# A Mamba-and-attention kernel: decay arguments from split cumulative sums, the skip term and the inter-chunk scaling on ScalarE

## The chip, the cores and the metric

The kernel runs on one core of a Trainium2 chip. The metric is the device time of one execution in microseconds (us). It was timed three times: 1801.76, 1801.88 and 1803.28 us, median 1801.88. A further execution was recorded by the hardware profiler.

## What is computed

The input is x of 8 rows by 1024 positions by 256. The reference, cut to the part that the change touches (the state-space block; the attention over the 8 rows of a position, the router and the eight experts follow it):

```python
proj = einsum('bld,pd->blp', rmsnorm(layernorm(x)), in_proj_w)   # z, x_ssm (512 each), B, C (128 each), dt (8)
xh = silu(conv_b + sum_k xp[:, k:k+L, :] * conv_w[:, k])          # causal, 4 taps
dt = softplus(dt_raw + dt_bias); dA = exp(-exp(A_log) * dt); dtx = dt[..., None] * xh
h = h * dA_t[:, :, None, None] + dtx_t[..., None] * B_t[:, :, None, :]
y_t = einsum('bhpn,bhn->bhp', h, C_t)
y = ys + D * xh
y = y * silu(z);  out = residual + einsum('bli,di->bld', y, out_proj_w)
```

There are 8 heads of 64 columns and a state of 128.

## The kernel before

The sequence is cut into 8 chunks of 128 positions and the rows into 4 pairs; a pair of a chunk is a unit, of which there are 32 (r = 0, 1 is the row in the pair). `Schedule` (L55) runs a software pipeline: in pass u the stage with lag g works on unit u - g. Stage A1 (lag 0) normalises x, projects it and convolves; A2 (lag 1) does the state-space step; A3 (lag 2) gates, projects out and normalises; B1 (lag 3) makes Q, K and V; B2 (lag 7) the attention; B3 (lag 8) its output and norm; B4 (lag 9) the router's logits. Each engine has its instructions written out in a fixed order (`body`: PE L594, ScalarE L887, VectorE L1221, GpSimd L1559, SyncE L453), with semaphores between them. The engines don't reorder, so an instruction that waits holds back all behind it on its engine. After the last pass with A2, `drain` bodies finish the B stages; then come sorting by expert and the expert layers.

Within a chunk the state-space step is a masked product. For row r and head h, em[s, t] = exp(cum[t] - cum[s]) times the product of B and C, for s up to t. On PE, `args` (L507) fills both banks of pY: per half an identity-times-`future` matmul in bf16 puts -1e30 where s is after t, and four fp32 matmuls (L514) put cum[t] there, from da (dt times -exp(A_log)) spread over the columns against the triangular `upto`. ScalarE's `decays` (L800) takes the exponential head by head with bias ncum = -cum[s], eight instructions a row. The product of B and C (`bc`, L690) goes through pV and a ScalarE copy into SBUF, and `mask` (L421) multiplies it in, for r=0 on GpSimd, for r=1 on VectorE. `intra` (L521) then adds, per 128 columns, the skip term (xhT times a diagonal of D, L523) and two heads' em times dtx (L525). `inter` (L518) multiplies C with the carried state into pW (r=0) and pV (r=1); VectorE's `between` (L1119) scales it per head with ex and writes y, `within` (L1128) adds intra, `carry` (L1134) updates the state. `taps` (L1147) are the three VectorE steps of the convolution on pX, after ScalarE's copy (L974) and scaling (L977). `biased` (L1140) and ScalarE's `values` (L815) take Q, K and V out of pY (r=0) and pX (r=1); `context` (L1113) sums the weighted values that GpSimd or VectorE made (`weighted`, L414).

PE's order in a full pass: cumulative sums (L609, L610), `summed` (transposes of the context, L537), hT transposes (L617), z (L623), yT transposes (L631), args(0), router (L638), xh transposes (L644), output projection (L649), xn transposes (L654), `attended` (L658), xb transposes (L662), tok (B and dt, L667), args(1), cb (L676), xs (L683), bc (L690), inter(0), intra(0), QKV of r=0 (L705), new_state(0), inter(1), intra(1), new_state(1), QKV of r=1 (L720).

## Time and profile before

| | us |
|---|---|
| median of the three timed runs | 1801.88 |
| the profiled execution's own time | 1804.24 |
| its span in the trace | 1802.5 |
| PE (TensorE matmul) busy | 1564.3 |
| VectorE (DVE) busy | 1339.2 |
| GpSimd (POOL) busy | 1328.5 |
| ScalarE (ACT) busy | 998.9 |

Busy time counts what an engine executes and leaves its waits out. PEld is the weight load, which overlaps PE. An fp32 matmul of the program shows as two records. Groups below name a line of the kernel, the engine, the operation, and out<-in; a bracket after a row is the idle time just before it and what released it.

### The profile page before, as it was taken

What the parts mean: (1) busy time and instruction counts of PE and PEld (TensorE: products, weight loads), DVE (VectorE), ACT (ScalarE), POOL (GpSimd) and SP (SyncE); (2) the same over time, 40 slices, a digit from 0 to 9 for tenths busy, and PEclk for the clock granted to TensorE, in tenths of its full rate; (3) what the DMA queues carried; (4) which work ended last, traced back from release to release, by engine and by line L of the source; (5) the groups of instructions that cost most, each with busy time, mean ns of one, the idle gap of its engine ahead of it and who ended that gap; (6) DMA issues with size and microseconds to landing.
All of it is one profiled execution on the core that took longest, in us unless ns stands there. A gap on an engine that the chain in (4) does not pass through costs nothing. (4 is left out here: it accounts for less than half of the span.)

```text
span 1802.5 us, 30714 instructions
## 1 busy us (share of the span) xinstructions
PE 1564.3 (87%) x8509; PEld 1243.8 (69%) x8510; DVE 1339.2 (74%) x2449; ACT 998.9 (55%) x2116; POOL 1328.5 (74%) x1392
## 2 busy tenths in 40 slices
PE   2899989999999999999999999999879962888881
PEld 1677767777777777777777777777668951666661
DVE  2333448888888888888888888888876837377775
ACT  2466555666666666666666666666522111355553
POOL 3354447888888888888888888888875734477764
PEclk9899999999999999999999999999989975999996
DMA  3000100010001100000001100000010030333331
GB/s 107 13 18 19 35 17 25 24 31 30 29 29 34 51 30 29 29 29 29 29 29 41 46 29 29 29 29 29 24 41 24 23 115 22 94 104 122 123 100 43
DMA packets 55740, 78.19 MB, mean 43 GB/s; under 512 B 6477, under 2 KB 48128, under 8 KB 55296
## 3 DMA queue, kind: packets, MB, share of 16 engines
q1 hardware_dynamic: 46496, 50.17, 8.5%
q0 software_dynamic: 9184, 27.28, 4.9%
q8 instruction: 30, 0.49, 0.1%
q14 instruction: 30, 0.25, 0.0%
HBM read 52.00 MB, written 26.35 MB: 43 GB/s over the span
## 5 line engine op out<-in xcount | busy, mean ns | idle before, releaser
L417 POOL TENSOR_TENSOR spread<-qkv,pr 128x2048 f32<-128x2048 f32 x52 | 235.4, 4527 | 9.8 <-POOL pr L1621 9.3
L425 DVE TENSOR_TENSOR em<-em,bc 128x1024 f32<-128x1024 f32 x32 | 130.6, 4082 | 80.4 <-ACT em L805 80.4
L805 ACT ACTIVATE em<-pY,ncum 128x128 f32<-128x128 f32 x512 | 138.8, 382 | 60.8 <-PE pY L514 60.8
L1151 DVE SCALAR_TENSOR_TENSOR pX<-xs,conv_w,pX 128x256 f32<-128x256 f32 x384 | 159.0, 481 | 15.8 <-ACT pX L977 14.6
L1103 DVE TENSOR_TENSOR spread<-qkv 128x2048 f32 (+1 forms) x64 | 152.7, 2386 | 10.8 <-issue 10.8
L1110 DVE TENSOR_REDUCE sc<-spread 128x128 f32<-128x2048 f32 x64 | 146.4, 2288 | 2.2
L525 PE MATMUL pZ<-dtx,em 128*128 128x64 f32 x1024 | 142.5, 262 | 0.0
L514 PEld LDWEIGHTS pY<-upto,da 128*128 128x128 f32 x1024 | 135.5, 192 | 5.0 <-issue 0.3
L514 PE MATMUL pY<-upto,da 128*128 128x128 f32 x1024 | 135.8, 276 | 0.0
L525 PEld LDWEIGHTS pZ<-dtx,em 128*128 128x128 f32 x1024 | 134.9, 192 | 0.0
L499 PE MATMUL pX<-w_in,xnT 128*128 128x512 f32 x256 | 118.6, 607 | 2.5 <-DVE qkv L1145 2.5
L499 PE MATMUL pZ<-w_out,yT 128*128 128x256 f32 x512 | 118.2, 385 | 1.1 <-ACT yT L844 1.1
L1117 DVE TENSOR_REDUCE cx<-spread 128x256 f32<-128x2048 f32 x52 | 118.3, 2274 | 0.0
L683 PE MATMUL pX<-xnT,w_in 128*128 128x256 f32 x512 | 115.7, 379 | 0.0
L499 PE MATMUL pX<-w_qkv,xbT 128*128 128x512 f32 (+1 forms) x256 | 90.8, 497 | 25.8 <-ACT xhT L1001 25.8
L1600 POOL TENSOR_TENSOR dtx<-xh,dt 128x512 f32<-128x512 f32 x64 | 65.6, 1046 | 63.1 <-ACT xh L926 63.1
L523 PE MATMUL pZ<-skip,xhT 128*128 128x128 f32 x512 | 109.3, 295 | 3.2 <-DVE y L1132 3.2
L683 PEld LDWEIGHTS pX<-xnT,w_in 128*128 128x128 f32 x512 | 97.3, 190 | 13.2
L523 PEld LDWEIGHTS pZ<-skip,xhT 128*128 128x128 f32 x512 | 82.4, 191 | 34.4 <-issue 34.4
L499 PEld LDWEIGHTS pZ<-w_out,yT 128*128 128x128 f32 x512 | 96.5, 193 | 13.7 <-ACT yT L844 1.5
L1613 POOL TENSOR_TENSOR state<-state,ex 128x512 f32 (+1 forms) x64 | 67.7, 1057 | 49.6 <-PE pW L519 35.4
L499 PEld LDWEIGHTS pX<-w_qkv,xbT 128*128 128x128 f32 x256 | 46.2, 189 | 82.7 <-ACT xhT L1001 49.8
(324 smaller groups left out, 4350.1 us busy)
## 6 DMA issues: line engine op xcount, KB each, us to landing
xa<-in_x SPq DMA_DIRECT2D x32, 256.0 KB, 2.8
xr<-in_x SPq DMA_DIRECT2D x32, 256.0 KB, 3.1
rows_d<-x SPq DMA_DIRECT2D x32, 256.0 KB, 2.2
x1r<-rows_d SPq DMA_DIRECT2D x32, 256.0 KB, 3.1
rows_d<-h SPq DMA_DIRECT2D x32, 256.0 KB, 2.2
qkv<-in_w SPq DMA_DIRECT2D x2, 2048.0 KB, 10.2
w_in<-in_w_in SPq DMA_DIRECT2D x1, 1288.0 KB, 5.7
out<-y,idx POOLq DMA_INDIRECT x71, 2.5
```

Source lines behind the costliest of these rows:

```text
L417: engine.tensor_tensor(into[:, r, :, :].rearrange("p (h d) s -> p h d s", d=AD), vals[:, ring_of(p.unit(B2)), :, :].rearrange("p o (h d) s ...
L425: engine.tensor_tensor(em[:, r, :, :], em[:, r, :, :], bc[:, r, :].unsqueeze(1).to_broadcast([P, NH, P]), ALU.mult).then_inc(m_ok[r], 1)
L499: mm = nc.tensor.matmul(out, lhs(k), weights[:, k, start_col:start_col + cols], start=(k == 0), stop=(k == kn - 1))
L514: mm = nc.tensor.matmul(pY[:, half_, i * P:(i + 1) * P], da[:, r, hd:hd + 1].to_broadcast([P, P]), upto[:], start=False, stop=(i == 3), sk ...
L523: nc.tensor.matmul(out[:, b * P:(b + 1) * P], xhT[:, b, r, :], skip[:, b, :], start=True, stop=False, skip_group_check=True)
L525: mm = nc.tensor.matmul(out[:, hd * HD:(hd + 1) * HD], em[:, r, hd, :], dtx[:, r, hd * HD:(hd + 1) * HD], start=False, stop=True, skip_gro ...
L683: mm = nc.tensor.matmul(xT_v[:, b, :, :], w_in[:, k, COL_X + b * P:COL_X + (b + 1) * P], xnT[:, k, :, :], start=(k == 0), stop=(k == KC - 1))
L805: ins = nc.scalar.activation(em[:, r, hd, :], pY[:, hd // 4, (hd % 4) * P:(hd % 4 + 1) * P], ACT.Exp, bias=ncum[:, r, hd:hd + 1])
L1103: v.tensor_tensor(prod[:, r, :, :], qk[:, group_of(p.unit(B2)), DM:2 * DM], qk[:, slot_of(p.unit(B2), r), 0:DM].to_broadcast([P, ROWS, DM] ...
L1110: v.tensor_reduce(sc[:, r, :, :].rearrange("p h s -> p s h"), prod[:, r, :, :].rearrange("p s (h d) -> p s h d", d=AD), AX.X, ALU.add).the ...
L1117: v.tensor_reduce(cx[:, r, :], weigh[:, r, :, :], AX.X, ALU.add).then_inc(cx_ok, 1)
L1151: ins = v.scalar_tensor_tensor(xT_v[:, b, :, :], xs[:, b, :, k:k + P], conv_w[:, b, k:k + 1], xT_v[:, b, :, :], ALU.mult, ALU.add)
```

## The change

- `args` no longer multiplies da in fp32. A new matmul makes the cumulative sum transposed (48 rows: three copies of 16 row-heads by 128 positions) in pV. VectorE splits it into three bf16 parts (`rounded` three times, `rest` twice) in cumT_h. `args` then needs bf16 matmuls alone: the mask, one of 512 columns that subtracts cum[s], and four of 128 columns that add cum[t]. ncum goes, and the exponential is one instruction a row.
- The skip matmuls go. ScalarE's `skipped` writes D times xh into y, eight instructions a row, and `grown` scales pW or pV in place per head, eight a row; `between` becomes a plain add.
- Both masks run on VectorE, with the product of B and C read from pV; the bc matmuls move to the start of the next pass, the copy goes.
- xs comes before tok and cb on PE, in two halves for ScalarE, and args(1) after cb. QKV of r=1 goes to pW and the free half of a pY bank.
- A new stage A0, lag 0, takes the statistics of xa; all other lags rise by one. On SyncE the h store comes first in a pass and the xa load later.
- On GpSimd first_norm moves behind da, which is three times as wide. In the set-up the skip diagonals go and small constants come.

The diff, cut to its core (indentation shortened, unchanged lines mostly left out):

```diff
+CUM = 2 * P
+CUMT = CUM + 32
+PARTS, HEADS = 3, 2 * NH
...
-return self._hold(("tick", per, n), lambda u: u * per + n, per * (max(self.schedule.lags) + self.schedule.units))
+return self._hold(("tick", per, n), lambda u: (u - self.schedule.lags[1]) * per + n, per * (max(self.schedule.lags) + self.schedule.units))
...
-MAIN = Schedule([0, 1, 2, 3, 7, 8, 9], UNITS)
-A1, A2, A3, B1, B2, B3, B4 = MAIN.lags
+MAIN = Schedule([0, 1, 2, 3, 4, 8, 9, 10], UNITS)
+A0, A1, A2, A3, B1, B2, B3, B4 = MAIN.lags
...
@@ pe @@
+    rows = slice(0, PARTS * HEADS)
     for half_ in range(2):
+        first = r * NH + 4 * half_
         nc.tensor.matmul(pY[:, half_, :], ident_h[:], future[:].unsqueeze(1).to_broadcast([P, 4, P]),
+        nc.tensor.matmul(pY[:, half_, :], cumT_h[rows, :], less_of[rows, first:first + 4].unsqueeze(2).to_broadcast([PARTS * HEADS, 4, P]),
+                         start=False, stop=False, skip_group_check=True)
         for i in range(4):
-            hd = 4 * half_ + i
-            mm = nc.tensor.matmul(pY[:, half_, i * P:(i + 1) * P], da[:, r, hd:hd + 1].to_broadcast([P, P]),
-                                  upto[:], start=False, stop=(i == 3), skip_group_check=True)
+            mm = nc.tensor.matmul(pY[:, half_, i * P:(i + 1) * P], head_of[rows, first + i:first + i + 1].to_broadcast([PARTS * HEADS, P]),
+                                  cumT_h[rows, :], start=False, stop=(i == 3), skip_group_check=True)
     return mm
...
-        nc.tensor.matmul(out[:, b * P:(b + 1) * P], xhT[:, b, r, :], skip[:, b, :], start=True, stop=False, skip_group_check=True)
         for hd in (2 * b, 2 * b + 1):
-                                  dtx[:, r, hd * HD:(hd + 1) * HD], start=False, stop=True, skip_group_check=True)
+                                  dtx[:, r, hd * HD:(hd + 1) * HD], start=True, stop=True)
...
+        pe.wait_ge(cbT_sb, p.now(A2))
+        pe.wait_ge(yin_ok, p.prev(A2, 2))
+        for r in range(2):
+            mm = nc.tensor.matmul(pV[:, r * P:(r + 1) * P], cb_new[:, 1, r, :], cb_new[:, 0, r, :], start=True, stop=True)
+        mm.then_inc(bc_ps, 1)
         pe.wait_ge(da_ok, p.now(A2))
-        bank_free(pe, p, (yin_ok, p.prev(A2, 2)), (bc_sb, p.prev(A1)))
-        rhs = da[:, :, :].rearrange("p r h -> p (r h)")
-        nc.tensor.matmul(pV[:, 0:16], upto[:], rhs, start=True, stop=True)
-        nc.tensor.matmul(pV[:, 16:32], ones[:], rhs, start=True, stop=True).then_inc(cum_ps, 1)
+        rhs = da[:, 0, :, :].rearrange("p r h -> p (r h)")
+        nc.tensor.matmul(pV[:, CUM:CUM + 16], upto[:], rhs, start=True, stop=True)
+        nc.tensor.matmul(pV[:, CUM + 16:CUM + 32], ones[:], rhs, start=True, stop=True)
+        nc.tensor.matmul(pV[0:PARTS * HEADS, CUMT:CUMT + P], da[:, :, :, :].rearrange("p a r h -> p (a r h)"), upto[:],
+                         start=True, stop=True).then_inc(cum_ps, 1)
...
+        pe.wait_ge(parts, p.now(A2, SPLIT))
...
+        bank_free(pe, p, (xh_sb, p.now(A2)), (xhT_ok, p.prev(A1)))
+        for b in range(XB):
+            for k in range(KC):
+                mm = nc.tensor.matmul(xT_v[:, b, :, :], w_in[:, k, COL_X + b * P:COL_X + (b + 1) * P],
+                                      xnT[:, k, :, :], start=(k == 0), stop=(k == KC - 1))
+            if b % 2:
+                mm.then_inc(xs_ps, 1)
...
+    if p.runs(A2):
+        bank_free(pe, p, (xbT_sb, p.now(B1)), (xnT_sb, p.now(A1)), (exp_ok, p.prev(A2, 2, 1)))
+        args(p, 1).then_inc(arg_ps, 1)
...
+        bank_free(pe, p, (yin_ok, p.prev(A2, 2, 1)), (cbT_sb, p.now(A1)), (lg_sb, p.now(B4)), (qkv_sb, p.prev(B1, 2)))
+        project(pW[:, :], lambda k: xbT[:, k, 1, :], w_qkv, KC, 0, 2 * DM)
+        pe.wait_ge(v_sb, p.prev(B1, 2, 1))
+        project(pY[:, 1, DM:2 * DM], lambda k: xbT[:, k, 1, :], w_qkv, KC, 2 * DM, DM).then_inc(qkv_ps, 1)
...
@@ act @@
-    for hd in range(NH):
-        ins = nc.scalar.activation(em[:, r, hd, :], pY[:, hd // 4, (hd % 4) * P:(hd % 4 + 1) * P], ACT.Exp,
-                                   bias=ncum[:, r, hd:hd + 1])
-    return ins
+    return nc.scalar.activation(em[:, r, :, :].rearrange("p h t -> p (h t)"), pY[:, :, :].rearrange("p a t -> p (a t)"), ACT.Exp)
...
+def grown(p, r, bank):
+    act.wait_ge(inter_ps, p.prev(A2, 2, r + 1))
+    act.wait_ge(ex_ok, p.now(A2))
+    for hd in range(NH):
+        ins = nc.scalar.activation(bank[:, hd * HD:(hd + 1) * HD], bank[:, hd * HD:(hd + 1) * HD], ACT.Copy, scale=ex[:, 1, r, hd:hd + 1])
+    ins.then_inc(inex_ok, 1)
+def skipped(p, r):
+    act.wait_ge(xh_sb, p.now(A2))
+    for hd in range(NH):
+        ins = nc.scalar.activation(y[:, r, hd * HD:(hd + 1) * HD], xh[:, r, hd * HD:(hd + 1) * HD], ACT.Copy, scale=d_skip[:, hd:hd + 1])
+    ins.then_inc(skip_ok, 1)
...
+    if p.runs(A2):
+        act.wait_ge(yT_ps, p.now(A3))
+        skipped(p, 0)
+    if p.runs(A1):
+        act.wait_ge(conv, p.prev(A1, CONV))
+        act.wait_ge(halo_out, p.prev(A1))
+        for n in range(2):
+            act.wait_ge(xs_ps, p.prev(A1, 2, n + 1))
+            copy(xs[:, 2 * n:2 * n + 2, :, TAPS - 1:], xT_v[:, 2 * n:2 * n + 2, :, :]).then_inc(xs_sb, 1)
+            act.wait_ge(xs_sb, p.prev(A1, 2, n + 1))
+            for b in (2 * n, 2 * n + 1):
+                ins = nc.scalar.activation(xT_v[:, b, :, :], xT_v[:, b, :, :], ACT.Identity,
+                                           bias=conv_b[:, b:b + 1], scale=conv_w[:, b, TAPS - 1:TAPS])
+            ins.then_inc(conv, 1)
     if p.runs(A1):
-    if p.runs(A2):
-        decays(p, 1).then_inc(exp_ok, 1)
     if p.runs(A1):
         copy(cb_new[:, 0:2, :, :], pW[:, :].rearrange(t4, c=2, r=2)).then_inc(cbT_sb, 1)
+    if p.runs(A2):
+        decays(p, 1).then_inc(exp_ok, 1)
+        grown(p, 0, pW)
+        skipped(p, 1)
     if p.runs(A1):
         nc.scalar.activation(dt_e[:], dt_in[:], ACT.Exp).then_inc(soft, 1)
-        act.wait_ge(xs_ps, p.now(A1))
-        act.wait_ge(conv, p.prev(A1, TAPS))
-        act.wait_ge(halo_out, p.prev(A1))
-        copy(xs[:, :, :, TAPS - 1:], xT_v).then_inc(xs_sb, 1)
-        act.wait_ge(xs_sb, p.now(A1))
-        for b in range(XB):
-            ins = nc.scalar.activation(xT_v[:, b, :, :], xT_v[:, b, :, :], ACT.Identity,
-                                       bias=conv_b[:, b:b + 1], scale=conv_w[:, b, TAPS - 1:TAPS])
-        ins.then_inc(conv, 1)
-    if p.runs(A3):
-        act.wait_ge(ln_c, p.now(A3, LNM))
-        norm_rows(s1, s1, nm_c, rs_c).then_inc(s1n_ok, 1)
-    if p.runs(A1):
-        act.wait_ge(bc_ps, p.now(A1))
-        act.wait_ge(m_ok[0], p.now(A2))
-        act.wait_ge(m_ok[1], p.now(A2))
-        copy(bc[:], pV[:, 0:2 * P].rearrange("p (r t) -> p r t", r=2)).then_inc(bc_sb, 1)
-    if p.runs(B1):
-        values(p, 0, pY[:, :, :])
-    if p.runs(B3):
-        act.wait_ge(ln_f, p.now(B3, LNM))
-        norm_rows(s2, s2, nm_f, rs_f).then_inc(s2n_ok, 1)
     if p.runs(A1):
-        act.wait_ge(conv, p.now(A1, TAPS))
-        act.wait_ge(intra_ps, p.now(A2, 2))
+    if p.runs(B1):
+        values(p, 0, pY[:, 1, 0:DM])
+    if p.runs(A2):
+        grown(p, 1, pV)
+    if p.runs(A1):
+        act.wait_ge(conv, p.now(A1, CONV))
         nc.scalar.activation(xhT[:], xT_v, ACT.Silu).then_inc(xhT_ok, 1)
+    if p.runs(A3):
+        act.wait_ge(ln_c, p.now(A3, LNM))
+        norm_rows(s1, s1, nm_c, rs_c).then_inc(s1n_ok, 1)
+    if p.runs(B3):
+        act.wait_ge(ln_f, p.now(B3, LNM))
+        norm_rows(s2, s2, nm_f, rs_f).then_inc(s2n_ok, 1)
     if p.runs(B1):
-        values(p, 1, pX[:, :, :])
+        values(p, 1, pY[:, 1, DM:2 * DM])
...
@@ dve @@
+def mask(p, r):
+    dve.wait_ge(exp_ok, p.prev(A2, 2, r + 1))
+    dve.wait_ge(bc_ps, p.now(A2))
+    v.tensor_tensor(em[:, r, :, :], em[:, r, :, :], pV[:, r * P:(r + 1) * P].unsqueeze(1).to_broadcast([P, NH, P]),
+                    ALU.mult).then_inc(m_ok[r], 1)
+split = slice(0, PARTS * HEADS)
+cum_rows = pV[split, CUMT:CUMT + P]
+def rounded(p, n, source):
+    if n > 0:
+        dve.wait_ge(parts, p.prev(A2, SPLIT, 2 * n))
+    v.tensor_copy(cumT_h[split, :], source).then_inc(parts, 1)
+def rest(p, n, source):
+    dve.wait_ge(parts, p.prev(A2, SPLIT, 2 * n + 1))
+    v.scalar_tensor_tensor(cumT[split, :], cumT_h[split, :], later[split, n:n + 1], source, ALU.mult, ALU.add).then_inc(parts, 1)
 def between(p, r, bank):
-    dve.wait_ge(inter_ps, p.prev(A2, 2, r + 1))
-    dve.wait_ge(ex_ok, p.now(A2))
-    dve.wait_ge(yT_ps, p.now(A3))
-    yr = y[:, r, :].rearrange("p (h d) -> p h d", h=NH)
-    v.tensor_tensor(yr, bank.rearrange("p (h d) -> p h d", h=NH), ex[:, 1, r, :].unsqueeze(2).to_broadcast([P, NH, HD]),
-                    ALU.mult).then_inc(yin_ok, 1)
+    dve.wait_ge(inex_ok, p.prev(A2, 2, r + 1))
+    dve.wait_ge(skip_ok, p.prev(A2, 2, r + 1))
+    v.tensor_tensor(y[:, r, :], bank, y[:, r, :], ALU.add).then_inc(yin_ok, 1)
...
-        v.tensor_copy(sm[:, 1:3, :, :].rearrange("p a r h -> p (a r h)"), pV[:, 0:32]).then_inc(decay, 1)
+        v.tensor_copy(sm[:, 1:3, :, :].rearrange("p a r h -> p (a r h)"), pV[:, CUM:CUM + 32]).then_inc(decay, 1)
+        dve.wait_ge(arg_ps, p.prev(A2, 2))
+        rounded(p, 0, cum_rows)
     if p.runs(B1):
-    if p.runs(A1):
-        dve.wait_ge(xa_in, p.prev(A1, 16, 16))
-        dve.wait_ge(xn_ok, p.prev(A1))
-        norm_stats(ln_a, lambda n: p.prev(A1, 2, n), xa, st_a, mv_a)
+    if p.runs(A2):
+        rest(p, 0, cum_rows)
     if p.runs(A2):
-        v.tensor_tensor(sm[:, 0, :, :].rearrange("p r h -> p (r h)"), pV[:, 16:32],
-                        sm[:, 1, :, :].rearrange("p r h -> p (r h)"), ALU.subtract)
-        v.tensor_scalar(ncum[:].rearrange("p r h -> p (r h)"), pV[:, 0:16], -1.0, None, ALU.mult).then_inc(decay, 1)
+        rounded(p, 1, cumT[split, :])
+        v.tensor_tensor(sm[:, 0, :, :].rearrange("p r h -> p (r h)"), pV[:, CUM + 16:CUM + 32],
+                        sm[:, 1, :, :].rearrange("p r h -> p (r h)"), ALU.subtract).then_inc(decay, 1)
+        rest(p, 1, cumT[split, :])
+        rounded(p, 2, cumT[split, :])
     if p.runs(B2):
         scores(p)
     if p.runs(A3):
         routes(p)
     if p.runs(B2):
         total(p)
+    if p.runs(A2):
+        mask(p, 0)
+    if p.runs(B3):
+        second_sum(p)
+    if p.runs(A0):
+        dve.wait_ge(xa_in, p.prev(A0, 16, 16))
+        dve.wait_ge(xn_ok, p.now(A1))
+        norm_stats(ln_a, lambda n: p.prev(A0, 2, n), xa, st_a, mv_a)
+    if p.runs(A1):
+        dve.wait_ge(xs_sb, p.prev(A1, 2, 1))
+        dve.wait_ge(halo_in, p.now(A1))
+        taps(p, 0)
     if p.runs(A1):
-    if p.runs(B3):
-        second_sum(p)
-    if p.runs(A2):
-        mask(dve, v, p, 1)
     if p.runs(B2):
         context(p, 0)
     if p.runs(A2):
+        mask(p, 1)
+    if p.runs(A2):
         between(p, 0, pW[:, :])
+    if p.runs(A2):
+        within(p, 0)
     if p.runs(A1):
-        dve.wait_ge(xs_sb, p.now(A1))
-        dve.wait_ge(halo_in, p.now(A1))
-        taps(p, 0)
-    if p.runs(A2):
-        within(p, 0)
+        taps(p, 1)
+    if p.runs(A2):
         carry(p, 0)
     if p.runs(A1):
-        taps(p, 1)
         taps(p, 2)
     if p.runs(A2):
         between(p, 1, pV[:, :])
         within(p, 1)
     if p.runs(B1):
-        biased(p, 0, pY[:, :, :])
+        biased(p, 0, pY[:, 0, :])
     if p.runs(A2):
         carry(p, 1)
     if p.runs(B2):
         context(p, 1)
     if p.runs(B1):
-        biased(p, 1, pX[:, :, :])
+        biased(p, 1, pW[:, :])
...
@@ pool @@
-    if p.runs(A2):
-        mask(pool, g, p, 0)
...
-    if p.runs(A3):
-        first_norm(p)
...
-        g.tensor_tensor(da[:], dt[:], neg_a[:].unsqueeze(1).to_broadcast([P, 2, NH]), ALU.mult).then_inc(da_ok, 1)
+        g.tensor_tensor(da[:, :, :, :], dt[:].unsqueeze(1).to_broadcast([P, PARTS, 2, NH]),
+                        neg_a3, ALU.mult).then_inc(da_ok, 1)
+    if p.runs(A3):
+        first_norm(p)
...
@@ sp @@
-    if p.runs(A1) and p.first > A1:
-        sp.wait_ge(xn_ok, p.prev(A1))
-        sp.dma_start(xa[:], x_unit(x_v, p.unit(A1))).then_inc(xa_in, 16)
+    if p.runs(B4):
+        sp.wait_ge(hb_ok, p.now(B4))
+        sp.dma_start(x_unit(h_v, p.unit(B4)), h[:]).then_inc(h_out, 16)
...
+    if p.runs(A0) and p.first > A0:
+        sp.wait_ge(xn_ok, p.now(A1))
+        sp.dma_start(xa[:], x_unit(x_v, p.unit(A0))).then_inc(xa_in, 16)
```

## Rows read from the trace of the kernel before

**Rows 1.** The page's first part: busy us, share of the span, instructions.
```profile
PE 1564.3 (87%) x8509; PEld 1243.8 (69%) x8510; DVE 1339.2 (74%) x2449; ACT 998.9 (55%) x2116; POOL 1328.5 (74%) x1392
```

**Rows 2.** The windows of two passes: length, busy us of each engine, granted clock, DMA.
```profile
152.47:191.14 38.67, 35.80 (x197) 27.59 (x196) 15.24 (x41) 23.19 (x50) 17.24 (x29) 1.00 0.07 21
...
701.56:741.95 40.39, 38.95 (x223) 30.98 (x222) 35.52 (x59) 26.77 (x58) 35.80 (x37) 1.00 0.10 32
```

**Rows 3.** The line of the first cumulative-sum matmul, two records a pass, from 307.4 us.
```profile
L609 PE MATMUL pV<-da,upto x16: 179/220/263, 307.4 to 589.4; 128*128 128x16 f32 x16
...
L609 PE MATMUL pV<-da,upto x20: 179/220/263, 912.5 to 1276.1; 128*128 128x16 f32 x20
```

**Rows 4.** PE's timeline in a full pass: start us, us, what.
```profile
707.89 2.85 PE L499 MATMUL pX<-w_qkv,xbT 128*128 128x512 f32 x8 [0.92 <-ACT xhT L1001]
...
711.62 0.65 PE L490 MATMUL pY<-ident,cx 128*128 128x128 f32 x4 [0.52 <-DVE cx L1117]
712.11 0.60 PE L490 MATMUL pW<-ident,h 128*128 128x128 f32 x4
...
716.85 0.38 PE L510 MATMUL pY<-future,ident_h 128*128 128x512 bf16 x1
...
719.07 0.96 PE L499 MATMUL pW<-w_r,hT 128*128 128x8 f32 x8
...
730.20 1.89 PE L676 MATMUL pW<-xnT,w_in 128*128 128x256 f32 x8
...
735.38 0.61 PE L690 MATMUL pV<-cb_new 128*128 128x128 f32 x4
...
736.69 0.38 PE L523 MATMUL pZ<-skip,xhT 128*128 128x128 f32 x2
736.91 0.56 PE L525 MATMUL pZ<-dtx,em 128*128 128x64 f32 x4
737.30 0.44 PE L523 MATMUL pZ<-skip,xhT 128*128 128x128 f32 x2
```

**Rows 5.** PE's timeline in the sorting stage.
```profile
1510.69 2.08 PE L744 MATMUL pZ<-state,spread 128*128 128x144 bf16 x16 [3.30 <-POOL state L1656]
```

**Rows 6.** VectorE's timeline in a full pass.
```profile
706.69 0.68 DVE L1125 TENSOR_TENSOR y<-pV,ex 128x512 f32<-128x512 f32 x1
...
711.48 0.68 DVE L1145 TENSOR_TENSOR qkv<-pX,qkv_b 128x512 f32 x1
...
732.61 4.71 DVE L425 TENSOR_TENSOR em<-em,bc 128x1024 f32<-128x1024 f32 x1 [2.03 <-ACT em L805]
```

**Rows 7.** GpSimd's timeline in a full pass.
```profile
708.44 1.27 POOL L1518 TENSOR_TENSOR h<-s,ln_g 128x512 f32<-128x512 f32 x1 [1.90 <-DMA rows_d<-h]
...
711.01 2.37 POOL L1647 TENSOR_TENSOR y<-y,sz 128x1024 f32<-128x1024 f32 x1
...
731.72 4.52 POOL L417 TENSOR_TENSOR spread<-qkv,pr 128x2048 f32<-128x2048 f32 x1 [0.42 <-POOL pr L1621]
```

**Rows 8.** ScalarE's timeline in a full pass.
```profile
703.69 1.28 ACT L997 ACT_TABLE_LOAD   x1
...
706.82 1.02 ACT L1001 ACTIVATE xhT<-pX 128x1024 f32<-128x1024 f32 x1
...
712.82 0.59 ACT L906 COPY hT<-pW 128x512 f32<-128x512 f32 x1
...
716.18 1.03 ACT L910 ACTIVATE sz<-pX 128x1024 f32<-128x1024 f32 x1 [2.78 <-PE pX L499]
...
730.40 2.18 ACT L805 ACTIVATE em<-pY,ncum 128x128 f32<-128x128 f32 x8 [1.84 <-PE pY L514]
...
736.63 1.91 ACT L977 ACTIVATE pX<-pX,conv_b,conv_w 128x256 f32<-128x256 f32 x4
```

**Rows 9.** The page's group of the exponentials.
```profile
L805 ACT ACTIVATE em<-pY,ncum 128x128 f32<-128x128 f32 x512 | 138.8, 382 | 60.8 <-PE pY L514 60.8
```

**Rows 10.** PE's timeline in the last pass with all of A2.
```profile
1306.40 0.46 PE L523 MATMUL pZ<-skip,xhT 128*128 128x128 f32 x2 [3.20 <-DVE y L1132]
```

More of the change, by code:

```diff
@@ L1085, in _ @@
             dve.wait_ge(consts, 1)
-            dve.wait_ge(skip_ok, 1)
-            for b in range(XB):
-                ins = v.tensor_scalar(skip[:, b, :], ident[:], skip_of[:, b:b + 1], None, ALU.mult)
-            ins.then_inc(skip_ok, 1)
             for c in range(KC):
@@ L1277, in body @@
                 if p.runs(B1):
-                    biased(p, 0, pY[:, :, :])
+                    biased(p, 0, pY[:, 0, :])
                 if p.runs(A2):
```

88 lines of the change are left out of this document (36 added, 52 removed).

## Prediction

> **What bounds the kernel now.** I read the busy line of the page first: PE 87%, DVE 74%, POOL 74%, ACT 55% [rows 1]. Shares over a whole span hide stages, so next the windows. One pass of the main loop in which all stages run takes 40.39 us: PE is busy for 38.95 of it, POOL 35.80, DVE 35.52, ACT 26.77 [rows 2]. The cumulative-sum matmul opens each pass; between 307.4 and 1276.1 us it starts 24 passes, 40.36 us each [rows 3]. In a pass PE stands still twice, 0.92 us for ScalarE's xhT (pX must come free) and 0.52 us for VectorE's last context reduction [rows 4]. The rest is back to back: PE's own work is the bound, with two other engines within 4 us of it.
>
> **What it takes off PE.** Each intra call loses four skip matmuls, 0.22 us for each pair of records [rows 4]: 8 a pass, 1.8 us. Each args call is 2.22 us (716.85 to 719.07): twice a 0.22 us bf16 mask matmul and four fp32 matmuls of 0.22 us. These become one more 512-column bf16 matmul and four of 128 columns. The only bf16 row of such a width is the sorting stage's, 144 columns: (2.08 - 0.32)/15 = 0.117 us each [rows 5], at a granted 1.2 GHz; at the 2.4 GHz of a pass and for 128 columns that is 0.052, and I take 0.056. Dearest is the pace of the fp32 64-column matmuls, 0.39/4 = 0.098 [rows 4]. So A = 2 x (0.22 + 0.22 + 4 x 0.056) = 1.33 us, at most 1.66; the pass saves 1.8. The transposed cumulative sum adds two fp32 records of 128 columns, 0.22. Sum: 38.95 - 1.8 - 1.8 + 0.2, about 35.6 us.
>
> **VectorE and GpSimd.** The mask of r=1 on DVE shows 4.71 us, from 732.61 to 737.32, but POOL's spread product runs until 736.24 [rows 6, 7]: the multiply itself is the 1.08 us behind it. A DVE add of which one input is in PSUM takes its usual 0.68 us (from 711.48) in the middle of a POOL product (711.01 to 713.38) [rows 6, 7]. The new masks read pV, so I price each at 1.15 us: DVE 35.5 - 4.7 + 2.3, plus five small operations for the three-part rounding at 0.17 each, makes 34.0. The two scaled sums become plain sums of the same size. POOL loses a mask that is no dearer than its 2.37 us product of the same size, and one wait behind DVE: about 32.5. Three of the rounding operations read SBUF alone, as the old mask did, and may have to stand behind POOL's y product: cheapest 0, dearest its 2.37 us. DVE has some 3 us of room in a pass of 37, so most of that is hidden, and I carry 0.3 us as allowance. The Trainium skill (SBUF — State Buffer, Who interferes with whom) says that a DVE instruction with two SBUF inputs, or a two-port copy, is held until GpSimd's instruction has ended; by that the roundings and then the scores come the full 2.4 us late, and the allowance would be nearer 1 us. The old mask's row agrees for two inputs; no row of before shows such a copy.
>
> **ScalarE.** The exponentials go from 16 instructions (8 take 2.18 us) to two of about 1.0 us, as the 1024-element Silu (1.03); the bc copy goes [rows 8]. It gains 32 scalings of 64 elements with a per-head factor. The price p of one: the exponential has one such operand and 128 elements, (2.18 - 0.38)/7 = 0.257 us apart [rows 8, 9]; 64 elements less, at (1.03 - 0.59)/512 = 0.86 ns each (Silu against the 512-element copy), leave 0.20. The four convolution scalings of 256 elements, with two operands, take 1.91 us: at most 0.48 apart, which gives up to 0.31 for 64. I take 0.21, nearer to the row with one operand; ends 0.20 and 0.30. The Trainium skill (ScalarE: Activation LUTs, What ACT_TABLE_LOAD costs) gives 186 ns + 0.833 ns an element, 93 ns for each pointer operand and an overlap of 93 ns, so 0.24 us here; by that the pass below is 0.7 us longer. No row of before shows a 64-element scaling. Busy sum: 26.8 - 2.3 - 0.4 + 0.2 + 32 x 0.21, near 31. No engine is over 35.6.
>
> **The new ring.** Sums are not enough, because ScalarE now stands between PE and DVE with a strict order. I walk it, each piece a difference of starts in rows:
> - PE from the hT transposes (712.11) to where the bc matmuls stood (735.38): 23.27 us, less two args at 2.21: 18.85 [rows 4]. All of this stays ahead of the end of args(1); only the order of xs, tok and cb changes. So 18.85 + 2A = 21.5.
> - ScalarE from there: 0.2 for the matmul's end (730.20 to 730.40), exponential 1.0, grown(0) 8p, skipped(1) 8p, dt_e 0.2, the Ln and Silu loads with their small calls 706.82 - 703.69 = 3.13, values(0) 0.5, grown(1) 8p, 0.1 for the last end [rows 4, 8]: 5.1 + 24p = 10.2.
> - DVE behind grown(1): between, within, biased(0), carry, context(1), biased(1), which in before run from 706.69 to 712.16, 5.5 us [rows 6]. Then PE may transpose: hT now waits for biased(1), since r=1 of QKV moves into pW.
> Ring: 29.5 + 2A + 24p = 29.5 + 2.7 + 5.0 = 37.2, with the allowance 37.5 us. This ring is longer than PE's 35.6: PE will wait some 2 us, now for DVE at the start of the pass. The xhT wait goes, since the second QKV bank is no longer pX. The wait is queued ahead of hT, z and all that follows on PE. POOL's first_norm and second_norm wait for s1n and s2n, which ScalarE now makes after grown(1): Silu and two pairs of rows at 1.0 us each put s2n at +3; two operations like the 1.27 us one put h at +6, the product of 2.37 puts y at +8.4 us [rows 7]. PE wants it for yT at 5.5 + (716.85 - 712.11) - 0.9 = +9.4; covered by 1 us. Statistics of xa a unit ahead take 0.9 us out of DVE's start and put it where DVE waits for the convolution; their DMA is issued at the norm, several us before its use, and on SP the h store is now first instead of last, ahead of nothing that is due.
>
> **Sum.** 24 full passes at 40.36 - 37.5 = 2.9: 69 us. The five passes before them (38.67 us in the row of one [rows 2]) have no context to wait for: PE 38.67 - 3.4 = 35.3 at most, the ring without its cx tail near 33; I take 4.4 each, 22 us. The two passes before those, without QKV, have the ring against little PE work: 0. The extra first pass holds only statistics that were there already; set-up trades a few small DVE operations for POOL ones; drain and experts are unchanged: 0. Together 91 us. The profiled execution took 1804.2 us (span 1802.5), the median is 1801.9; 1804.2 - 91 = 1713, and 2.4 less against the median: **1711 us**.
>
> **Rivals.**
> 1. The waits that I placed fall away, PE's 35 us is the pass: 24 x 5.3 + 5 x 5.5 = 155 us, 1647. For it: every engine's sum is under 35.6. Against: ScalarE's order. Chance 0.08.
> 2. The ring holds, but ScalarE's scalings cost 0.25 to 0.30, or DVE falls behind by the port: 38.5 to 39.7 a pass, so 15 to 45 us there and 15 before, 1742 to 1772. For it: in-place PSUM scalings of the convolution are the dearer kind. Chance 0.25.
> 3. Slower: short scalings don't overlap and cost the whole duration of the exponential, 0.38 us (its mean, 382 ns [rows 9]). Ring 29.5 + 2.7 + 9.1 = 41.3: +1.0 x 24, little back from the five, +6 for the two passes where ScalarE is bare: about 1825. It decides from p = 0.34. Against: the same row shows 8 in 2.18 us. Chance 0.07. A mask that still stands behind POOL (+3.6 us twice) would give as much; 0.02.
> 4. Nothing changes: PE's savings are exactly eaten by the new wait: p near 0.33. Chance 0.03.
> PE's clock: the passes run at 1.00 granted, 2.4 GHz [rows 2]. An idle of 2 us should not change that: after 3.20 us of idle a skip pair of the last pass showed 0.46 us [rows 10], 0.38 in a full pass [rows 4], and not the double.
>
> **Numbers.** The forecast has 0.55, own range 1690 to 1735. Ends of the unknowns: A = 1.30, p = 0.20 and no allowance give 36.9 and about 1695; part of rival 1 takes me to 1678. A = 1.66 and p = 0.30 give 40.0 and, with 12 to 15 us from the early passes, 1780; I stop at 1772. About 0.2% (3.6 us) is what a measurement can tell from no change. Faster 0.88, within 0.03, slower 0.09.
>
> **What would show it.** A pass of 37 to 38 us; ScalarE's scalings 0.2 us apart; DVE masks of 1.2 us; args calls near 1.35 us; PE idle about 2 us before the cx or hT transposes, released by DVE; ScalarE without a gap from the second exponentials to grown(1), and DVE's between(1) waiting for it. I am wrong if PE waits elsewhere, if between(1) doesn't wait, or if the passes before 307 us gain less than those after.

## The result, and the profile after

The changed kernel takes 1754.38 us (median of four executions, 1753.09 to 1761.22) against 1802.31 of the kernel before beside it: a ratio of 0.974, 95% interval 0.972 to 0.977. Forecast were 1711 us, with a range from 1678 to 1772. The sign and the range held; half of the expected gain is missing.

The profiled execution took 1761.2 us (span 1759.5), 7 more than its median; the differences below are between profiled spans (before 1802.5). First the busy line of the page, against [rows 1]:

```profile
PE 1523.6 (87%) x7678; PEld 1122.8 (64%) x7678; DVE 1348.8 (77%) x2603; ACT 1142.5 (65%) x2692; POOL 1167.4 (66%) x1366
```

PE has 41 us less to do, GpSimd 161 less, ScalarE 144 more, as intended. The groups of ScalarE's new instructions and of its exponential (busy us, mean ns of one, idle before them), against [rows 9]:

```profile
L826 ACT ACTIVATE y<-xh,d_skip 128x64 f32<-128x64 f32 x512 | 130.0, 361 | 0.0
...
L806 ACT ACTIVATE em<-pY 128x1024 f32<-128x1024 f32 x64 | 65.0, 1016 | 31.3 <-PE pY L516 31.3
...
L819 ACT ACTIVATE pV<-pV,ex 128x64 f32<-128x64 f32 x256 | 54.8, 309 | 4.6 <-PE pV L521 4.6
```

Then the windows of two neighbouring full passes, of the first 5 us of each, and of all 22 from 355.0 us on (start and end, length, busy us of PE, PEld, DVE, ACT and POOL, granted clock, DMA):

```profile
671.28:711.41 40.13, 38.36 (x195) 27.55 (x196) 35.61 (x64) 31.24 (x76) 29.32 (x36) 0.96 0.10 33
711.41:749.84 38.43, 36.67 (x196) 26.71 (x196) 35.43 (x64) 31.25 (x76) 30.05 (x36) 1.00 0.12 34
...
671.28:676.28 5.00, 4.57 (x13) 2.53 (x14) 4.55 (x14) 1.17 (x2) 4.84 (x8) 0.66 0.41 135
711.41:716.41 5.00, 4.58 (x16) 2.39 (x17) 4.55 (x14) 1.17 (x2) 4.84 (x8) 1.00 0.45 134
...
355.00:1220.70 865.70, 827.01 (x4292) 595.93 (x4291) 780.17 (x1382) 687.03 (x1673) 655.45 (x771) 0.98 0.11 33
```

There are two kinds of full pass, where [rows 3] had one: 38.43 us at a granted clock of 1.00 and 40.13 at 0.96, nearly in turn. The average, 865.7/22 = 39.35, needs 12 of the longer and 10 of the shorter. The 1.70 us between them all lie in the first 5 us, where the clock averages 0.66: inside them it stands for over 3 us at 0.50, the lower of its two levels (1.2 GHz instead of 2.4):

```profile
672.60:675.90 3.30, 3.30 (x8) 1.74 (x7) 3.04 (x9) 0.59 (x1) 3.22 (x6) 0.50 0.41 137
```

PE's timeline shows where, first in a long pass, then in a short one:

```profile
671.28 0.66 PE L490 MATMUL pY<-ident,cx 128*128 128x128 f32 x4 [1.33 <-DVE cx L1129]
672.37 1.01 PE L490 MATMUL pW<-ident,h 128*128 128x128 f32 x4 [0.43 <-POOL h L1569]
673.18 4.97 PE L499 MATMUL pX<-w_in,xnT 128*128 128x512 f32 x8
...
711.41 0.66 PE L490 MATMUL pY<-ident,cx 128*128 128x128 f32 x4 [1.34 <-DVE cx L1129]
712.49 0.65 PE L490 MATMUL pW<-ident,h 128*128 128x128 f32 x4 [0.42 <-POOL h L1569]
712.98 3.60 PE L499 MATMUL pX<-w_in,xnT 128*128 128x512 f32 x8
...
717.29 0.38 PE L511 MATMUL pY<-future,ident_h 128*128 128x512 bf16 x1
717.60 0.39 PE L513 MATMUL pY<-less_of,cumT_h 48*128 48x512 bf16 x1
717.83 0.38 PE L516 MATMUL pY<-cumT_h,head_of 48*128 48x128 bf16 x4
...
719.00 1.06 PE L499 MATMUL pW<-w_r,hT 128*128 128x8 f32 x8
...
734.92 1.13 PE L521 MATMUL pW<-state,cb 128*128 x2
...
750.92 1.06 PE L490 MATMUL pW<-ident,h 128*128 128x128 f32 x4 [0.42 <-POOL h L1569]
```

Both wait 1.3 us for VectorE's context and 0.4 for GpSimd's h. That is near the "some 2 us" of the forecast, which had all of it wait for VectorE. In the long pass z then takes 4.97 us instead of 3.60, and hT 1.01 instead of 0.65. ScalarE, VectorE and GpSimd of the short pass:

```profile
735.02 1.02 ACT L806 ACTIVATE em<-pY 128x1024 f32<-128x1024 f32 x1 [1.03 <-PE pY L516]
736.08 1.72 ACT L819 ACTIVATE pW<-pW,ex 128x64 f32<-128x64 f32 x8
737.67 2.04 ACT L826 ACTIVATE y<-xh,d_skip 128x64 f32<-128x64 f32 x8
...
742.77 0.61 ACT L834 COPY qkv<-pY 128x256 f32 x1
743.16 1.72 ACT L819 ACTIVATE pV<-pV,ex 128x64 f32<-128x64 f32 x8
744.73 1.09 ACT L1013 ACTIVATE xhT<-pX 128x1024 f32<-128x1024 f32 x1
745.64 1.16 ACT L811 ACTIVATE s<-s,nm_c,rs_c 128x256 f32<-128x256 f32 x2
```

```profile
713.45 1.37 DVE L1145 CAST cumT_h<-cumT 48x128 bf16<-48x128 f32 x1
...
737.36 1.21 DVE L1135 TENSOR_TENSOR em<-em,pV 128x1024 f32<-128x1024 f32 x1
...
744.91 0.69 DVE L1156 TENSOR_TENSOR y<-pV,y 128x512 f32<-128x512 f32 x1 [1.14 <-ACT pV L819]
...
749.70 0.68 DVE L1175 TENSOR_TENSOR qkv<-pW,qkv_b 128x512 f32 x1
```

```profile
747.02 1.28 POOL L1576 TENSOR_TENSOR x<-s,xr 128x512 f32<-128x512 f32 x1 [3.28 <-ACT s L811]
748.25 1.27 POOL L1567 TENSOR_TENSOR h<-s,ln_g 128x512 f32<-128x512 f32 x1
749.60 1.27 POOL L1569 TENSOR_TENSOR h<-h,ln_b 128x512 f32<-128x512 f32 x1
```

The walk of the forecast can be laid on this. PE, from hT (712.49) to the end of the second args call (734.92): 22.43 us. ScalarE until grown(1) ends (744.91 with the hand-over): 9.99. VectorE until its biased(1) ends (750.38): 5.47. Until the next hT (750.92) 0.54 more. Together 38.43, the pass. But VectorE's tail is not what the next hT waits for: biased(1) ends at 750.38, GpSimd's h at 750.87, and hT starts 0.05 us behind h. It is so in each of the 22 full passes. So the last piece, from 744.9 on, runs over ScalarE's xhT and its rows of s1 (1.9 us) and then GpSimd's first_norm (x) and the two steps of h (3.9 us), 6.0 us in all with the hand-overs; VectorE's 5.5 stand beside it.

Where the 43.0 us of the two spans come from, by the first cumulative-sum matmul of each pass: it starts first at 40.2 us instead of 45.7 (+5.5; the convolution's input xs now comes earlier on PE); seven passes take 240.0 instead of 261.7 (+21.7); the next 24 take 940.5 instead of 968.6 (+28.1); and from the last of these starts to the end of the span it is 538.8 instead of 526.5: **12.3 us lost**, in the drained passes.

In the drained passes ScalarE's x0b shows what it waits for, and PE's next step behind it:

```profile
1352.39 1.09 ACT L811 ACTIVATE x0b<-x1r,mrb 128x256 f32<-128x256 f32 x2 [8.79 <-DMA x1r<-rows_d]
1353.39 0.56 ACT L854 COPY cxT<-pY 128x512 f32<-128x512 f32 x1
1358.92 0.59 ACT L884 COPY hT<-pW 128x512 f32<-128x512 f32 x1 [4.65 <-PE pW L490]
```

```profile
1354.01 0.61 PE L581 MATMUL pZ<-o_b,rows_of_part 128*128 128x512 bf16 x1 [3.97 <-ACT cxT L854]
```

It stands 8.8 us for the load of x1r, and PE 4 us behind it. On SyncE this load now comes after the h store, which waits for GpSimd's h.

### The profile page after: what moved, and what is told of

Same layout as the page of the kernel before. It is cut to its first block, busy times and chain, and to the rows that moved or that the text cites. A ratio compares the mean times of both kernels' runs of the same rounds, so it can differ in the third digit from the quotient of the medians.

```text
span 1759.5 us, 29835 instructions
## 1 busy us (share of the span) xinstructions
PE 1523.6 (87%) x7678; PEld 1122.8 (64%) x7678; DVE 1348.8 (77%) x2603; ACT 1142.5 (65%) x2692; POOL 1167.4 (66%) x1366
## 4 chain that ended last, share of the span: by engine, by line
PE 62%; ACT 12%; POOL 9%; issue 8%; DVE 7%; DMA 1%; ACTq 1%; POOLq 0%; SPq 0%; DVEq 0%
PE pX L499 7%; PE pZ L499 6%; PE pX L676 6%; PE pY L499 5%; PE pX L761 4%; PE pY L761 4%; PE pZ L526 3%; PE pW L687 3%; PE pZ L585 3%; PE pY L544 3%; POOL h L1567 2%; PE pW L499 2%; PE pW L490 2%; PE pY L513 2%; POOL h L1569 2%
## 5 line engine op out<-in xcount | busy, mean ns | idle before, releaser
L499 PE MATMUL pX<-w_in,xnT 128*128 128x512 f32 x256 | 139.3, 696 | 0.0
L826 ACT ACTIVATE y<-xh,d_skip 128x64 f32<-128x64 f32 x512 | 130.0, 361 | 0.0
L499 PE MATMUL pY<-w_qkv,xbT 128*128 128x256 f32 (+1 forms) x376 | 124.7, 469 | 4.9 <-ACT xbT L899 4.9
L526 PE MATMUL pZ<-dtx,em 128*128 128x64 f32 x1024 | 123.0, 274 | 0.0
L924 ACT ACTIVATE sz<-pX 128x1024 f32<-128x1024 f32 x32 | 32.8, 1025 | 123.5 <-PE pX L499 123.5
L1576 POOL TENSOR_TENSOR x<-s,xr 128x512 f32<-128x512 f32 x32 | 40.8, 1275 | 102.5 <-ACT s L811 102.5
L499 PEld LDWEIGHTS pY<-w_qkv,xbT 128*128 128x128 f32 x376 | 70.9, 196 | 56.6 <-issue 47.7
L499 PEld LDWEIGHTS pX<-w_in,xnT 128*128 128x128 f32 x256 | 55.5, 228 | 62.3 <-issue 61.9
L544 PE MATMUL pY<-ident,state 128*128 128x128 f32 x384 | 92.9, 410 | 0.0
L544 PEld LDWEIGHTS pY<-ident,state 128*128 128x128 f32 x384 | 91.9, 335 | 0.0
```

The lines of the kernel that those rows point to most:

```text
L499: mm = nc.tensor.matmul(out, lhs(k), weights[:, k, start_col:start_col + cols], start=(k == 0), stop=(k == kn - 1))
L526: mm = nc.tensor.matmul(out[:, hd * HD:(hd + 1) * HD], em[:, r, hd, :], dtx[:, r, hd * HD:(hd + 1) * HD], start=True, stop=True)
L544: mm = nc.tensor.matmul(out[:, c, r, :], late[:, r, c * P:(c + 1) * P, s], ident[:], start=(s == 0), stop=(s == ROWS - 1), skip_group_chec ...
L826: ins = nc.scalar.activation(y[:, r, hd * HD:(hd + 1) * HD], xh[:, r, hd * HD:(hd + 1) * HD], ACT.Copy, scale=d_skip[:, hd:hd + 1])
```

## The experiments

Five questions: what lowers the clock, what sets the pass, what the drained passes lost, why the masks are short, and what the stage A0 is worth. Times are medians of four executions; each edit is made to the changed kernel unless said otherwise. All of these kernels compute the whole result. The edits are cut to their core, with waits and unchanged lines left out. The starts of passes named in the text are those of the first cumulative-sum matmul.

**e1_fill_start.** On PE, behind the cumulative sums:

```diff
     bank_free(pe, p, (qkv_sb, p.prev(B1, 2, -1)), ...)
+    for _ in range(5):
+        nc.tensor.matmul(pY[:, 0, 0:P], upto[:], ident[:], start=True, stop=True)
     summed(p)
```

> Five fp32 matmuls of 128 columns, about 0.22 us each (the cumulative-sum matmul L616, two records, takes 0.42 with its end), are added on PE behind the cumulative sums, where PE idles 1.34 us for DVE's last context; their result is overwritten. In the changed kernel every second full pass is 40.13 us at a granted clock of 0.96, the others 38.43 at 1.00, and the slow ones are slow in z and hT right behind the idle. Theory (the idle at the start of the pass lowers PE's clock): the idle falls to about 0.2 + 0.42 us, every pass takes 38.4 at 1.00, 13 passes gain 1.7 each: about 22 us less than the changed kernel, 1732. Rival (the alternation comes from something else, such as the DMAs or a two-pass pattern of the engines): PE work is only added in an idle: no change, 1754, alternation stays. Second rival (PE's own work is the bound after all): +1.1 a pass, 1781.

Measured: 1737.06 us (ratio 0.963, 0.961 to 0.964). The windows of 22 full passes and the start of one:

```profile
356.40:1201.90 845.50, 835.65 (x4514) 613.91 (x4512) 778.39 (x1382) 687.11 (x1674) 663.59 (x771) 1.00 0.11 34
```

```profile
702.99 1.38 PE L621 MATMUL pY<-ident,upto 128*128 128x128 f32 x10
704.40 0.66 PE L490 MATMUL pY<-ident,cx 128*128 128x128 f32 x4
705.47 0.66 PE L490 MATMUL pW<-ident,h 128*128 128x128 f32 x4 [0.42 <-POOL h L1571]
705.97 3.60 PE L499 MATMUL pX<-w_in,xnT 128*128 128x512 f32 x8
```

845.5/22 = 38.43 each, none longer: PE does 1.1 us more work a pass and the kernel is 17 us faster. The clock's fall hangs on the idle: between the profiled spans the gain is 20.0 us, about the 12 times 1.70 of the long passes. The wait for h stays at 0.42 us, and the pass at 38.43.

**e11_fill_two.** As e1, with `range(2)`.

> e1 with two matmuls in place of five: 0.44 us of PE's 1.34 us idle are filled, so that 0.9 + 0.42 us stay. e1 and e6 (0.6 to 0.8 us of idle left) had no pass at the lower clock, the changed kernel (1.76 us) more than half of them. Theory (the longer the idle, the oftener the clock falls): fewer passes at 40.13 than the changed kernel's 13, or none: 1732 to 1750. Rival (any idle at this place does it, and e1 only gains because the matmuls stand right ahead of the transposes): as the changed kernel, 1754.

Measured: 1743.67 us (0.967, 0.965 to 0.968). 0.70 us of the idle for cx stay, and the 22 passes take 848.9 us: 20 of 38.43, two of 40.13. Less idle, fewer falls of the clock: the theory holds, and "any idle at this place" falls.

**e3_fill_ring.** The same five matmuls as in e1, ahead of `args(p, 1)`.

> The same five matmuls as in e1, but right ahead of the second args call, which the forecast has on the ring (PE from hT to args(1), then ScalarE to its second scalings, then DVE to its last context), while PE's idle at the start stays. Theory (the ring sets the pass): 1.1 us more in each full pass, 24 x 1.1 and some in the five before: 1754 + 27 to 33 = 1781 to 1787. Rival (PE's sum sets the pass, and the idles are only slack shifted about): PE has 1.76 us of idle, so no change, 1754. Compared with e1, place alone tells the two apart.

Measured: 1794.94 us (0.996, 0.994 to 0.997), 41 more than the changed kernel and 58 more than e1 with the same work elsewhere. 22 full passes take 890.3 us, 40.47 each instead of 39.35: +1.12, what the matmuls take. The short ones are 39.53, the long ones 41.0 to 41.2. The early passes of 33.95 us grow by 1.1 too, to 35.05. PE's place ahead of the second args call is on the ring, its place at the start of the pass is not; the median is 8 us above the upper end of the expectation, while the profiled span (1787.3, +27.8 against that of the changed kernel) is inside it. Of the difference I have no account.

**e6_skip_early.** One move on ScalarE:

```diff
+    skipped(p, 1)
     decays(p, 1).then_inc(exp_ok, 1)
     grown(p, 0, pW)
-    skipped(p, 1)
```

> One move of e4 alone: ScalarE's skipped(1) ahead of the second exponentials. Theory (ring through ScalarE): 2.02 us leave the ring and the exponentials start 1.0 later, so 1.0 less a pass: 37.4 where the clock is 1.00. PE's idle at the pass start falls from 1.76 to about 0.8 us; if that no longer lowers the clock, all passes are 37.4 and the time is 1754 - 13 x 1.7 - 24 x 1.0 = about 1708; if it still does, about 1730. Rival (scalings of 2 us are covered by DVE's masks and taps, not on the ring): no change, 1754.

Measured: 1705.91 us (0.946, 0.945 to 0.948); 22 full passes in 823.7 us, 37.44 each and none longer:

```profile
346.60:1170.30 823.70, 806.66 (x4292) 587.61 (x4291) 778.60 (x1382) 692.28 (x1673) 663.29 (x771) 1.00 0.11 35
```

```profile
759.60 0.65 PE L490 MATMUL pY<-ident,cx 128*128 128x128 f32 x4 [0.34 <-DVE cx L1129]
760.69 0.65 PE L490 MATMUL pW<-ident,h 128*128 128x128 f32 x4 [0.43 <-POOL h L1569]
```

The pass loses the 1.0 us that left the ring, the idle goes to 0.34 + 0.43, and the clock holds. It now holds in the second pass of the start too, which takes 30.50 us instead of 33.55.

**e4_reorder.** ScalarE's skipped(1) as in e6, its tail in another order, and VectorE's carry(1) last:

```diff
+    skipped(p, 1)
     decays(p, 1).then_inc(exp_ok, 1)
...
-    values(p, 0, pY[:, 1, 0:DM])
     grown(p, 1, pV)
-    nc.scalar.activation(xhT[:], xT_v, ACT.Silu).then_inc(xhT_ok, 1)
     norm_rows(s1, s1, nm_c, rs_c).then_inc(s1n_ok, 1)
     norm_rows(s2, s2, nm_f, rs_f).then_inc(s2n_ok, 1)
+    values(p, 0, pY[:, 1, 0:DM])
+    nc.scalar.activation(xhT[:], xT_v, ACT.Silu).then_inc(xhT_ok, 1)
     values(p, 1, pY[:, 1, DM:2 * DM])
...
-    carry(p, 1)
     context(p, 1)
     biased(p, 1, pW[:, :])
+    carry(p, 1)
```

> Only orders change. ScalarE: skipped(1) goes ahead of the second exponentials, where it idles 1.03 us; behind the table loads come grown(1), the rows of s1 and s2, values(0), xhT, values(1). VectorE: context(1) and biased(1) ahead of carry(1). Theory (the ring through ScalarE sets the pass): args(1)'s exponential starts 1.0 us later, but 2.02 of scalings and 0.5 of values leave the ring: grown(1) ends at 743.9 instead of 744.9 in the pass of [711.41 to 749.84], the context 0.6 earlier again, h near 748.8 instead of 750.9. PE then has no idle: 36.7 to 37.0 a pass at 1.00, 24 x (39.3 - 36.9) = 58 us less: about 1697. Rival (what PE waits for is DVE's or GpSimd's own sum, or the order matters only by 0.6 us of the context): at most 0.6 a pass, 1740, and the alternation of the clock stays.

Measured: 1683.11 us (0.934, 0.932 to 0.935). The full passes:

```profile
346.10:1151.10 805.00, 805.00 (x4294) 586.47 (x4292) 759.37 (x1382) 689.04 (x1673) 662.98 (x771) 1.00 0.11 36
```

805.0 us for 22, 36.59 each, and PE is busy for all of it: now PE is the bound. Nothing was taken out of any engine's work; 71 us come from order alone, some 25 of them through the clock: 20 in the full passes and 5 in the two passes after the first, where it fell to 0.50 at 75.2 and 105.9 us in the changed kernel and does not here.

**e2_store_last.** On SyncE, in the drained passes only:

```diff
-    if p.runs(B4):
+    if p.runs(B4) and not drained(p):
         sp.wait_ge(hb_ok, p.now(B4))
         sp.dma_start(x_unit(h_v, p.unit(B4)), h[:]).then_inc(h_out, 16)
...
         sp.dma_start(x_unit(x1_v, p.unit(A3)), x1[:]).then_inc(x1_out, 16)
+    if p.runs(B4) and drained(p):
+        sp.wait_ge(hb_ok, p.now(B4))
+        sp.dma_start(x_unit(h_v, p.unit(B4)), h[:]).then_inc(h_out, 16)
```

> In the drained passes alone the h store goes back to the last place on SyncE; the passes before keep it first. Theory (there the x1r load stands behind the h store, which waits for GpSimd's h, so that ScalarE's x0b waits 8.8 us for the load and PE 3.7 to 4.0 for cxT): from the last cumulative sum to the end the changed kernel takes 12.3 us more than the kernel before; about 12 us less, 1742, and the x0b wait under 1 us. Rival (the drain is longer because the pipeline is one stage deeper or the clock is lower after idles): no change, 1754.

Measured: 1749.86 us (0.969, 0.966 to 0.972). In the profiled execution x0b no longer waits for the load:

```profile
1343.41 1.09 ACT L814 ACTIVATE x0b<-x1r,mrb 128x256 f32<-128x256 f32 x2 [0.17 <-ACT mrb L847]
```

Its last cumulative sum starts at 1220.4 us, as the changed kernel's (1220.7), and the rest takes 527.3 us instead of 538.8: 11.5 less. Part of this comes through the clock. From the last cumulative sum to the sorting stage, where it falls for good, the granted clock averages 0.88 over 209.5 us in the changed kernel, and here 0.94 over 195.9. The medians differ by 4.5 only; the changed kernel's other three executions were 7 us shorter than its profiled one, and they have no trace.

**e5_reorder_store.** e4 and e2 together, to read the store's part where all full passes are alike.

> e4's orders, and in the drained passes the h store last on SyncE, as in e2. In e2's profiled execution the drained passes ended 12 us sooner than in the changed kernel's, though the medians differ by 4.5 us only, beside passes that alternate at two clocks. e4 has passes of one length (36.59 us), so the store's part can be read there alone. Theory (the x1r load's place costs 12 us in the drain): 1683.1 - 12 = 1671. Rival (the 4.5 us of the medians are the whole worth): 1678.6; no worth at all: 1683.

Measured: 1673.43 us (0.928, 0.926 to 0.930), the fastest of all: 9.7 less than e4, between the two expectations (12 and 4.5 less). From the last cumulative sum on its trace takes 521.3 us against 529.9 of e4, 8.7 less. The order on SyncE costs some 9 to 11 us. More than this order moves that stretch: e7 and e8 below have the h store ahead of the load too, and their traces show 534 us for it, not 538.8.

**e7_mask_sbuf.** ScalarE copies the product of B and C into SBUF at the start of the pass, and `mask` reads it:

```diff
+    act.wait_ge(cum_ps, p.now(A2))
+    copy(bc[:], pV[:, 0:2 * P].rearrange("p (r t) -> p r t", r=2)).then_inc(bc_sb, 1)
...
-    v.tensor_tensor(em[:, r, :, :], em[:, r, :, :], pV[:, r * P:(r + 1) * P]...
+    v.tensor_tensor(em[:, r, :, :], em[:, r, :, :], bc[:, r, :]...
```

> The changed kernel, but the product of B and C is copied into SBUF by ScalarE at the start of the pass, where it idles, and both masks on VectorE read that copy, so both their inputs are in SBUF. Theory (a DVE instruction with two SBUF inputs waits for GpSimd's running one; the masks of the changed kernel are short, 1.16 and 1.21 us, because one input is in PSUM): mask(1), which stands at 737.4 where GpSimd's 4.53 us product starts at 737.7, shows 4 to 5 us, DVE's chain after it comes some 3 us later, and the pass grows by 2 to 3.5 us: 1754 + 24 x 2.7 = about 1820. Rival (the old mask was long for another reason, for instance because it merely waited for its inputs): masks of 1.1 to 1.2 us, no change, 1754.

Measured: 1761.69 us (0.977, 0.976 to 0.979), +7. Neither expectation holds: the full passes stay at 38.43 and 40.13, but one early pass grows from 34.01 to 39.99. In it PE waits 2.23 us for the mask, and behind that wait the clock falls (0.91 over the pass). The next pass gives 1.5 us back, and the two profiled spans differ by 0.1 us only, because the drained passes were some 4 us shorter; so that pass accounts for some 4.5 of the 7 us, and the rest is open. VectorE, then GpSimd, in that pass and in a full one:

```profile
271.53 4.32 DVE L1141 TENSOR_TENSOR em<-em,bc 128x1024 f32<-128x1024 f32 x1
...
744.02 1.44 DVE L1141 TENSOR_TENSOR em<-em,bc 128x1024 f32<-128x1024 f32 x1
```

```profile
270.26 4.51 POOL L425 TENSOR_TENSOR spread<-qkv,pr 128x2048 f32<-128x2048 f32 x1
...
744.34 5.51 POOL L425 TENSOR_TENSOR spread<-qkv,pr 128x2048 f32<-128x2048 f32 x1
```

Whoever comes second waits. At 270.26 GpSimd's product is first and the mask ends 1.08 us behind it; at 744.02 the mask is first by 0.3 us, and the product is the one that grows, by 1.0 us that GpSimd has to spare. The expectation had both starts, 737.4 and 737.7, and took no heed of which comes first; that the pass kept its length is luck of 0.3 us. The next two kernels take it away.

**e9_late_psum** and **e10_late_sbuf.** The changed kernel and e7, both with mask(1) behind between(0) and within(0):

```diff
-    mask(p, 1)
     between(p, 0, pW[:, :])
     within(p, 0)
+    mask(p, 1)
```

> The changed kernel with mask(1) on VectorE put behind between(0) and within(0), so that it comes some 1.4 us later, in the middle of GpSimd's 4.53 us product; its second input stays in PSUM. Both theories on the mask expect little: 1.2 us for the mask, its result 1.4 us later, near the start of PE's inter(1) (741.1, which waits for it) and not behind it: 1754, at most 1760.

> As e9, but with both inputs of the mask in SBUF, as in e7. There the full passes did not grow: mask(1) began 0.3 us ahead of GpSimd's product, took 1.44 us, and the product showed 5.51 instead of 4.53 us; in the one pass where the product was ahead (270.26 to 274.77) the mask showed 4.32 us and the pass 39.99 instead of 33.95. Theory (the one that comes second waits for the other's end, if VectorE reads SBUF twice): mask(1) shows 3.5 to 4.5 us in every full pass, ends near 743.3 instead of 739.9, PE's inter(1) and all behind it come 2.2 us later and more on VectorE: 2 to 3.3 us a pass, 1754 + 24 x 2.7 = about 1819. Rival (the long mask of e7 and of the kernel before is a wait for something else): as e9.

Measured: e9 1753.61 us (0.973, 0.971 to 0.974), e10 1833.78 (1.016, 1.014 to 1.018). The masks of one full pass, e9 and then e10, each in the middle of GpSimd's product:

```profile
701.86 1.21 DVE L1135 TENSOR_TENSOR em<-em,pV 128x1024 f32<-128x1024 f32 x1
```

```profile
733.36 4.50 DVE L1141 TENSOR_TENSOR em<-em,bc 128x1024 f32<-128x1024 f32 x1
```

```profile
738.02 1.12 PE L522 MATMUL pV<-state,cb 128*128 x2 [2.81 <-DVE em L1141]
```

In e9 GpSimd's product runs from 699.93 to 704.46, and the mask does not notice. In e10 it runs from 732.28 to 736.79, the mask ends at 737.86, and PE's inter(1) waits 2.81 us. The 21 passes from 363.7 to 1253.5 us average 42.4, and the clock in them is 0.94 (0.98 in the changed kernel's 22), so part of the 79 us is the clock again: by my estimate from these two averages, 30 to 35 us. The expectation of 1819 had left that out. In this order the one operand in PSUM is worth 80 us, more than the whole change; the copy on ScalarE, the other difference between e9 and e10, left the full passes of e7 as they were.

**e8_stats_back.** The stage A0 undone (the same two blocks go from their later places):

```diff
-MAIN = Schedule([0, 1, 2, 3, 4, 8, 9, 10], UNITS)
+MAIN = Schedule([0, 0, 1, 2, 3, 7, 8, 9], UNITS)
...
+    if p.runs(A0) and p.first > A0:
+        sp.wait_ge(xn_ok, p.prev(A1))
+        sp.dma_start(xa[:], x_unit(x_v, p.unit(A0))).then_inc(xa_in, 16)
     if p.runs(B4):
         sp.wait_ge(hb_ok, p.now(B4))
...
+    if p.runs(A0):
+        dve.wait_ge(xa_in, p.prev(A0, 16, 16))
+        dve.wait_ge(xn_ok, p.prev(A1))
+        norm_stats(ln_a, lambda n: p.prev(A0, 2, n), xa, st_a, mv_a)
     if p.runs(A2):
         rest(p, 0, cum_rows)
```

> One part of the change undone: the statistics of xa stand at VectorE's start again, in the pass that uses them, the stage A0 and its extra pass go, and the xa load comes first on SyncE, ahead of the h store. Theory (the part is off the ring, which runs through ScalarE): the three-part rounding comes 0.9 us later, where args(0) has 1.4 us to spare, and the pass keeps 38.43 or 40.13; 1750 to 1758. Rival (VectorE's start is on the ring, or the load ahead of the h store holds GpSimd's h): 0.9 us a pass more, 1776.

Measured: 1763.98 us (0.978, 0.976 to 0.980), +9.6. The full passes are the same as the changed kernel's to 0.1 us, as the theory has it; the early ones are 34.6 to 37.1 instead of 33.9 to 34.0, because the load of xa is late there:

```profile
183.35 0.75 DVE L1074 BATCH_NORM_STATS2 st_a<-xa 128x6 f32<-128x256 f32 x2 [2.45 <-DMA xa<-in_x]
```

PE then waits 1.72 us for the rounding behind it, and in two of these passes, of 36.79 and 37.10 us, the clock is 0.95. In the traces the early passes lose 8 us; the profiled spans differ by 2.8 only (1762.2 and 1759.5), because the drained passes were some 5 us shorter. So the part is worth 3 to 10 us, none of it in the full passes, where I had looked. This kernel takes the load's place on SyncE back too, and no run parts the two.

## Why the prediction was right, and where it was wrong

**The ring: right, and shown, but for its last link.** The pass is set by PE up to args(1) and then by ScalarE up to grown(1). e3 and e1 (the same work on and off the ring), e6 (1.0 us off the ring, 1.0 off the pass) and e4 (the rest moved, PE the bound) show that. Behind grown(1) the prediction put VectorE's tail of 5.5 us; the traces of the changed kernel, e1, e6 and e11 have GpSimd's h as what releases hT in every full pass, 0.5 us behind that tail. The prediction had worked h out, at +6, and had checked it against yT alone, not against hT, which comes first. e4 moved both tails at once, so no run alone tells what either is worth. PE's own pass without waits is 36.6 us, 35.6 forecast.

**The ring's size: 37.5 forecast, 38.43 measured.** The term A was mis-sized. An args call takes 719.00 - 717.29 = 1.71 us, not 1.33, and above the upper end of 1.66; two calls make 0.8 us, nearly the whole difference. I had priced the mask at [rows 4]'s 0.22; its successor now starts 0.31 behind it, and each group of four 128-column matmuls takes 0.31, not 0.22: 0.08 each, where I had scaled the sorting stage's row [rows 5] down to 0.056. The rest of PE came to 22.43 - 3.43 = 19.0 (18.85), ScalarE to 10.0 (10.2), VectorE to 5.5 (5.5). Then h comes 0.54 later; the sum had 0.3 at this place, but as an allowance for the roundings, which are off the ring. That the two nearly meet is luck.

**The price p: right.** 0.21 was taken. Eight PSUM scalings take 1.72 us, so (1.72 - 0.31)/7 = 0.20 apart, eight SBUF ones 2.04, so (2.04 - 0.36)/7 = 0.24. Sixteen of the first kind and eight of the second are on the ring: 16 x 0.20 + 8 x 0.24 = 5.1 us against 24p = 5.0. Rival 3 (0.38 each, no overlap) is out.

**PE's clock: wrong, and with the ring's size the dearest step.** "An idle of 2 us should not change that" rested on [rows 10], one matmul pair at the end of the main loop. The trace of the kernel before speaks against it 9 us further on, behind PE's waits of 3.20 and 2.12 us:

```profile
1315.40:1329.00 13.60, 6.84 (x20) 5.42 (x20) 11.10 (x11) 4.97 (x9) 8.84 (x7) 0.50 0.01 2
```

In the changed kernel, with 1.3 + 0.4 us of idle at the start of each pass, the clock falls to 0.50 for over 3 us in 12 of 22 passes; at 1.70 us each that is 20 us. e1, e11 and e6 show that the idle does it: 12 of 22 with 1.76 us, 2 with 1.1, none with 0.8 or 0.4. The kernel before had 0.92 + 0.52 us of idle a pass, more than e11's 1.1 but further apart (707.9 and 711.6 in [rows 4]), and a steady 1.00 [rows 2]. The Trainium skill (TensorE: Matmul & The Clock Gate, A second HAM failure mode: psum-queue depth-cycling) has a kernel in which short idles between groups of matmuls make the clock swing between its two levels; the traces here agree, with 1.00 and 0.50.

**SyncE's order: wrong.** "The h store is now first instead of last, ahead of nothing that is due" holds in full passes alone. In the drained ones the x1r load behind it is due at once, 8.8 us late: 9 to 11 us (e2, e5). I had looked at the queue in the pass whose timeline I had read, and put the drain at 0.

**The early passes and the start.** The five early passes gave 21 us of the 22 forecast. The two before them, priced at 0, gave 0.7; without the two falls of the clock there, which e6 and e4 do not have, it would have been some 5 more. The start gave 5.5 us, where I had 0: in the kernel before twelve taps there waited 8.39 us for xs and its scaling, and xs now comes earlier. The full passes should have given 69 and gave 28: 24 x 0.9 for the longer ring and 20 for the clock.

**The masks: right price, right reason, but a closer thing than I knew.** 1.15 was taken, 1.16 and 1.21 measured. I had called the mask itself short and its wait for GpSimd the rest [rows 6]; e9 and e10, alike but for where one operand lies (and the copy that puts it there), show it at 1.21 and 4.50 us. Three of the five rounding operations read SBUF alone: the cast at 713.45 takes 1.37 us and ends 0.1 us behind GpSimd's y product (712.39 to 714.74), as forecast, off the ring. The five were priced at 0.17 each, 0.85 us; they take 2.9, and VectorE is busy for 35.4 us a pass, not 34.0. As VectorE isn't the bound there, this costs nothing.

**VectorE's start.** The statistics were called a matter of 0.9 us; e8's median has 10 us; in its trace the early passes lose 8, behind a late load of xa.

## What to carry to other kernels

When work moves between engines, walk the ring and price the order, not the sums: here order alone was worth 71 us (e4), on top of the 48 of the change itself. Lay every engine's tail against each thing that waits for it: here it was GpSimd's h, 0.5 us behind the tail that had been priced. Where a new wait leaves PE idle each pass, count the clock too, and look whether a few throwaway matmuls in the gap are cheaper. Read a reordered DMA queue in every kind of pass, fill and drain as well as the full one.

## What the runs showed of the hardware beyond that

- TensorE's clock falls in one pass and holds in the next, with PE idle for the same 1.76 us in both. I found nothing in the rows ahead of the fall that tells the two apart; what picks the pass stays open.
- VectorE and GpSimd hold each other up both ways. With two SBUF operands VectorE's mask took 4.32 us when it came 1.3 us after GpSimd's product began, and GpSimd's product took 5.51 instead of 4.53 us when it came 0.3 us after the mask. The Trainium skill (SBUF — State Buffer, Who interferes with whom) says that the order of issue decides who blocks; the traces agree in both orders. A comparison that only looks at VectorE's duration misses half of it.
- ScalarE's short scalings are cheaper in PSUM, in place, than in SBUF: 0.20 against 0.24 us apart for 64 elements. The operand that holds the factor is of the same kind in both.
